# A one-layer language-model tower: attention with tiled fp32 products, rotation after the transpose, layer norms applied on ScalarE

## The diff under test

Attention is rewritten. Weight products (`queries_keys_values`, `projection`) are plain fp32, one matmul where there were three. Each head has 32 columns: queries are divided by their norm, staged with a swapped copy of their halves, transposed four heads at a time, and multiplied by a cos/sin table on the way from PSUM. Scores use row strips of 32 partitions, one for each key head; values use column strips of 32. The norm of the keys (and the factor 1/4) goes into the exponential as its scale. The normalised rows of both inner layer norms are written by ScalarE. The order of gathers, of the w1 split and of the DMA loads changes too. The expert slots are as before.

```diff
 # PE
-                    nc.tensor.matmul(o, kpad[:, a, g, :], qT[:, a, g // 2, :], start=True, stop=False)
-
-                    nc.tensor.matmul(o, cb[:, B_ID:B_ID + P], cb[:, B_MASK:B_MASK + REP * P],
+                    r = slice(HP * g, HP * g + HP)
+                    nc.tensor.matmul(bank(S_BANK + g), kT[r, a, :], qT[r, a, :], start=True, stop=False)
+                for g in range(KVH):
+                    nc.tensor.matmul(bank(S_BANK + g), cb[:, B_ID:B_ID + P], cb[:, B_MASK:B_MASK + REP * P],
                                      start=False, stop=True).then_inc(scores_ready, 1)
...
-                    ins = nc.tensor.matmul(bank(V_BANK), vz[:, p % 2, a, g * P:(g + 1) * P], prob[:, a, g, :],
-                                           start=(g == 0), stop=(g == KVH - 1))
+                    ins = nc.tensor.matmul(ps[HP * g:HP * (g + 1), V_BANK, :], vz[:, p % 2, a, HP * g:HP * (g + 1)],
+                                           prob[:, a, g, :], start=True, stop=True)
...
-                    last = split_product(ps[:, QKV_BANK + a, 0:QKV],
-                                         [(xT_hi[:, k, a, :], xT_lo[:, k, a, :]) for k in range(KC)],
-                                         [(wq_hi[:, k, :], wq_lo[:, k, :]) for k in range(KC)])
-                    last.then_inc(qkv_ready, 1)
+                    for k in range(KC):
+                        last = nc.tensor.matmul(ps[:, QKV_BANK + a, 0:QKV], xT[:, k, a, :], wq[:, k, :],
+                                                start=(k == 0), stop=(k == KC - 1))
+                last.then_inc(qkv_ready, 1)
...
 # the order of one turn on PE
                 q_transposes(i, 0)
                 k_transposes(i)
...
-                scores(i, 0, range(0, 2))
+                scores(i, 0)
                 if live(i - 1):
                     output_transposes(i - 1)
-                if live(i + 1) and i >= 1:
+                if live(i + 1):
                     queries_keys_values(i + 1)
-                scores(i, 0, range(2, KVH))
+                q_transposes(i, 1)
+                values(i, 0)
+                scores(i, 1)
...
 # ACT
                     nc.scalar.activation(prob[:, a, g, :], bank(S_BANK + g), ACT.Exp,
-                                         scale=float(HD) ** -0.5).then_inc(probs_ready, 1)
+                                         scale=rn[:, p % 2, c:c + 1]).then_inc(probs_ready, 1)
...
+            def normalised(p):
...
+                    nc.scalar.activation(xn[:, p % 2, a, :], h[:, 2 * p + a, :], ACT.Identity,
+                                         bias=nmr2[:, a:a + 1], scale=rstd2[:, a:a + 1]).then_inc(xn_ready, 1)
...
+            for c in range(PIECES):
+                high_weights(c)
+            normalised(0)
+            attention_input(0)
...
 # POOL, in the loop
-                    nc.gpsimd.tensor_tensor(qcos[:], qcos[:], qsin[:], ALU.add).then_inc(rope_added, 1)
...
-                    nc.gpsimd.tensor_tensor(q_lo, q_n, q_hi[:, :, 0].bitcast(F32),
-                                            ALU.subtract).then_inc(q_low_ready, 1)
...
 # DVE
-                V.tensor_tensor(dst, ps[:, n, :].rearrange("p (k a t) -> p k a t", k=KC, a=2), hi.bitcast(F32),
-                                ALU.subtract).then_inc(done, 1)
...
-                V.tensor_tensor(heads(qcos[:]), heads(qk_ps), cos, ALU.mult).then_inc(rotation_steps, 1)
...
+            def stage_queries(p):
...
+                V.tensor_tensor(q_rows[:, b, :, :, 0:16], q_ps, bc(rn_v, HD, 3), ALU.mult).then_inc(q_staged, 1)
+                V.tensor_tensor(q_rows[:, b, :, :, 16:24], q_ps[:, :, :, 8:16], bc(rn_v, HD // 2, 3),
+                                ALU.mult).then_inc(q_staged, 1)
+                V.tensor_tensor(q_rows[:, b, :, :, 24:32], q_ps[:, :, :, 0:8], bc(rn_v, HD // 2, 3),
+                                ALU.mult).then_inc(q_staged, 1)
...
+            def rotate_queries(p, a):
...
+                V.tensor_tensor(qT[:, a, :].rearrange("p (j t) -> p j t", j=REP),
+                                ps[:, T_BANK, :].rearrange("p (j t) -> p j t", j=REP), turn,
+                                ALU.mult).then_inc(q_rotated, 1)
...
             for step in range(8):
                 embedding_norms(0, step)
+            for c in range(PIECES):
+                low_weights(w1_f, c, c + 1)
```

More of the change, by code:

```diff
@@ L121, in attention_moe_program @@
         inv = sb("inv", [P, 2 * (HEADS + KVH)])
[L122 to L129, removed]
+        rn = sb("rn", [P, 2, 2 * (HEADS + KVH)])
+        kcos = sb("kcos", [P, 2, KVH, HD])
+        ksin = sb("ksin", [P, 2, KVH, HD])
+        qst = sb("qst", [P, 2, 2, HEADS * HP])
+        kst = sb("kst", [P, 2, 2, KVH * HP])
+        vz = sb("vz", [P, 2, 2, KVH * HP])
+        kT = sb("kT", [P, 2, P])
+        qT = sb("qT", [P, 2, REP * P])
         prob = sb("prob", [P, 2, KVH, REP * P])
@@ L361, in gather @@
                     compute_op=ALU.add).then_inc(done, 16)
[L363 to L382, removed]
+            def words(p):
+                for t in (2 * p, 2 * p + 1):
+                    pool.wait_ge(positions_in[max(n for n, (a, b) in enumerate(POS) if a <= t)], 16)
+                    gather(t, w_word, widx, words_added[t])
+            def segments(p):
+                for t in (2 * p, 2 * p + 1):
+                    pool.wait_ge(words_added[t], 16)
+                    gather(t, w_seg, sidx, segments_added[t])
@@ L384, in power, with embedding_power @@
             def power(out_ap, in_ap, done):
                 nc.gpsimd.tensor_tensor(out_ap, in_ap, half[:, 0:2], ALU.pow).then_inc(done, 1)
-            def embedding_power(p, steps):
-                pool.wait_ge(embedding_steps, LN_STEPS * p + steps)
+            def embedding_power(p):
+                pool.wait_ge(embedding_steps, LN_STEPS * p + 5)
                 power(rstd[:], var_e[:], rstd_ready)
-            embedding_power(0, 5)
-            for t in range(2, 4):
-                segments(t)
@@ L396, in _, with attention_power, expert_power @@
-            embedding_power(0, 14)
-            nc.gpsimd.memset(kpad[:].bitcast(F32), 0.0).then_inc(kpad_vz_ready, 1)
-            embedding_power(1, 5)
+            def attention_power(p):
+                pool.wait_ge(embedding_steps, LN_STEPS * p + 14)
+                if p >= 1:
+                    pool.wait_ge(xn_ready, 2 * p)
+                power(rstd2[:], var_e[:], rstd2_ready)
+            def expert_power(p):
+                pool.wait_ge(x2_steps, 5 * (p + 1))
+                if p >= 1:
+                    pool.wait_ge(x2_ready, 2 * p)
+                power(rstd3[:], var3[:], x2_rstd_ready)
@@ new lines, in scatter @@
+            def scatter(p):
+                pool.wait_ge(dest_ready, p + 1)
+                pool.wait_ge(x2_ready, 2 * (p + 1))
+                for t in (2 * p, 2 * p + 1):
+                    for k in range(TOPK):
+                        nc.gpsimd.indirect_dma_start(
+                            out=x_rows, out_offset=bass.IndirectOffsetOnAxis(ap=dest[:, t, k:k + 1], axis=0),
+                            in_=rows[:, t % (2 * RBUF), :], in_offset=None).then_inc(rows_sent[p % RBUF], 16)
+            pool.wait_ge(word_ids_in, 16)
@@ L400, in _ @@
+            words(0)
+            nc.gpsimd.memset(half[:], -0.5).then_inc(half_ready, 1)
+            words(1)
+            pool.wait_ge(seg_ids_in, 16)
+            segments(0)
             nc.gpsimd.memset(vz[:], 0.0).then_inc(filled, 1)
@@ L403, in _ @@
             nc.gpsimd.memset(pad_rows[:, D + 1:ROW], 0.0).then_inc(filled, 1)
-            embedding_power(1, 14)
+            segments(1)
             pool.wait_ge(filled, 4)
[L406 to L423, removed]
-                    nc.gpsimd.tensor_tensor(qcos[:], qcos[:], qsin[:], ALU.add).then_inc(rope_added, 1)
[L425 to L431, removed]
-                    nc.gpsimd.tensor_tensor(q_lo, q_n, q_hi[:, :, 0].bitcast(F32),
-                                            ALU.subtract).then_inc(q_low_ready, 1)
-                for t in later:
-                    segments(t)
-                if live(i - 2):
[L437 to L447, removed]
@@ new lines, in _ @@
+            nc.gpsimd.memset(vz_v[:, :, :, :, HD:HD + 1], 1.0).then_inc(vz_ready, 1)
+            pool.wait_ge(half_ready, 1)
+            embedding_power(0)
+            words(2)
+            attention_power(0)
+            segments(2)
+            embedding_power(1)
+            words(3)
+            attention_power(1)
+            segments(3)
+            for i in range(PAIRS):
+                if live(i - 2):
+                    expert_power(i - 2)
+                if live(i + 2):
+                    embedding_power(i + 2)
+                later = range(4 + 2 * i, 6 + 2 * i) if i < 2 else ()
+                for p in later:
+                    words(p)
+                if live(i + 2):
+                    attention_power(i + 2)
+                for p in later:
+                    segments(p)
```

(200 more changed lines are left out.)

393 lines of the change are left out of this document (142 added, 251 removed).

## The program it belongs to

```python
h = layernorm(W_word[x] + W_pos + W_seg[seg]) * gamma + beta
# attention on x = layernorm(h)
q, k, v = x @ Wq.T, x @ Wk.T, x @ Wv.T                   # 16, 4 and 4 heads of 16
q = q / (norm(q) + 1e-6);  k = k / (norm(k) + 1e-6)      # per head
q = q * cos + rotate_half(q) * sin;  k = k * cos + rotate_half(k) * sin
attn = softmax(where(causal, q @ k.T / 4, -inf))
h = h + (attn @ v) @ Wproj.T
# experts on x = layernorm(h)
top2 of x @ W_gate + b_gate
h = h + sum over the two of score * (relu(x @ W1[e] + b1[e]) @ W2[e] + b2[e])
```

## The kernel as it stood

| | before |
|---|---|
| median of three runs | 347.62 us |
| profiled execution, its time | 346.41 us |
| profiled execution, span | 344.6 us |
| TensorE busy | 249.5 us (72%), 1474 matmuls |
| VectorE busy | 240.6 us (70%), 774 instructions |
| ScalarE busy | 137.0 us (40%), 279 instructions |
| GpSimd busy | 168.4 us (49%), 154 instructions |
| mean granted TensorE clock | 0.925 |
| chain that ended last | TensorE 37%, VectorE 21%, GpSimd 14%, DMA 12%, issue 10%, ScalarE 4% |

### Its profile

How to read it: one execution, slowest core, us unless ns; L and a number is a source line. 1 busy time by engine, 2 the same in 40 slices (tenths; PEclk the granted TensorE clock), 3 DMA queues, 4 the chain that set the end, 5 groups by cost and what they waited for, 6 DMA issues and landing times.

```text
span 344.6 us, 6015 instructions
## 1 busy us (share of the span) xinstructions
PE 249.5 (72%) x1474; PEld 188.9 (55%) x1474; DVE 240.6 (70%) x774; ACT 137.0 (40%) x279; POOL 168.4 (49%) x154
## 2 busy tenths in 40 slices
PE   0006585899989989899899897601999999999000
PEld 0005442566748547466475654500999999999000
DVE  0366639295997987969869425684688888888285
ACT  1002154757465665575567652100343344443000
POOL 3777545565558768484343505173145454545200
PEclk9999899899999999999999999855799999999855
DMA  6453238421213218320010105355145443442397
GB/s 208 71 120 124 30 73 239 132 31 18 30 16 77 47 16 264 90 61 33 0 62 0 63 0 192 116 168 140 49 114 147 139 140 104 144 125 75 116 353 268
DMA packets 30654, 36.13 MB, mean 105 GB/s; under 512 B 3999, under 2 KB 28321, under 8 KB 30369
## 3 DMA queue, kind: packets, MB, share of 16 engines
q1 hardware_dynamic: 17968, 18.94, 18.7%
q0 software_dynamic: 8016, 12.63, 15.4%
q10 hardware_dynamic: 4640, 4.21, 3.7%
HBM read 23.26 MB, written 13.42 MB: 106 GB/s over the span
## 4 chain that ended last, share of the span: by engine, by line
PE 37%; DVE 21%; POOL 14%; DMA 12%; issue 10%; ACT 4%; SPq 1%; DVEq 0%; POOLq 0%; ACTq 0%
PE ps L469 8%; PE ps L471 7%; PE ps L470 7%; POOL x_rows L445 6%; PE ps L534 6%; POOL h L358 5%; DMA raw<-y_rows 4%; PE ps L682 3%; DMA h<-w_word,widx 3%; DMA h<-w_seg,sidx 3%; PE ps L703 2%; DVE bn L955 2%; POOL qst L432 1%; DVE h L974 1%; ACT qst L747 1%
## 5 line engine op out<-in xcount | busy, mean ns | idle before, releaser
L534 PE MATMUL ps<-prob,vz 128*128 128x512 f32 x128 | 63.2, 614 | 6.0 <-ACT prob L769 5.8
L451 POOL DMA_INDIRECT y_rows<-yd,to_row x39 | 38.2, 980 | 47.8 <-DVE yd L1303 45.0
L445 POOL DMA_INDIRECT x_rows<-rows,dest x32 | 35.2, 1101 | 29.6 <-DVE dest L1137 21.1
L747 ACT ACTIVATE xT_hi<-ps 128x256 fp32r<-128x256 f32 (+1 forms) x47 | 19.8, 421 | 72.5 <-PE ps L682 43.1
L534 PEld LDWEIGHTS ps<-prob,vz 128*128 128x128 f32 x128 | 22.7, 193 | 25.0 <-ACT prob L769 12.5
L769 ACT ACTIVATE prob<-ps 128x512 f32<-128x512 f32 x64 | 34.7, 599 | 3.4 <-PE ps L521 3.4
L519 PE MATMUL ps<-qT,kpad 128*128 128x512 f32 x64 | 31.5, 546 | 4.8 <-ACT kpad L747 2.3
L358 POOL DMA_INDIRECT h<-w_word,widx x16 | 25.5, 1593 | 8.8 <-DMA h<-w_pos 5.3
L358 POOL DMA_INDIRECT h<-w_seg,sidx x16 | 25.2, 1575 | 5.2 <-issue 3.1
L469 PE MATMUL ps<-w_hi,xT_hi 128*128 x78 | 26.2, 335 | 0.7 <-ACT xT_hi L747 0.7
L682 PE MATMUL ps<-cf,vz 128*128 128x128 f32 x78 | 16.2, 294 | 13.3 <-DMA vz<-x_rows 13.2
(11 more groups left out here) (141 smaller groups left out, 702.6 us busy)
## 6 DMA issues: line engine op xcount, KB each, us to landing
vz<-x_rows SPq DMA_DIRECT2D x39, 129.0 KB, 2.2
raw<-w SPq DMA_DIRECT2D x4, 1024.0 KB, 7.5
raw<-y_rows SPq DMA_DIRECT2D x16, 256.0 KB, 5.4
prob<-b SPq DMA_DIRECT2D x2, 1024.0 KB, 7.2
out<-h ACTq DMA_DIRECT2D x8, 256.0 KB, 5.4
h<-w_pos SPq DMA_DIRECT2D x3, 512.0 KB, 3.6
x_rows<-pad_rows ACTq DMA_DIRECT2D x1, 903.0 KB, 5.4
y_rows<-yd,to_row POOLq DMA_INDIRECT x39, 3.1
```

The source lines that it names most:

```text
L445: nc.gpsimd.indirect_dma_start(out=x_rows, out_offset=bass.IndirectOffsetOnAxis(ap=dest[:, t, k:k + 1], axis=0), in_=rows[:, t % (2 * RBUF ...
L451: nc.gpsimd.indirect_dma_start(out=y_rows, out_offset=bass.IndirectOffsetOnAxis(ap=to_row[:, t:t + 1], axis=0), in_=slot_y[:, n, :], in_of ...
L534: ins = nc.tensor.matmul(bank(V_BANK), vz[:, p % 2, a, g * P:(g + 1) * P], prob[:, a, g, :], start=(g == 0), stop=(g == KVH - 1))
L747: nc.scalar.activation(out_ap, in_ap, ACT.Copy).then_inc(done, 1)
```

## Forecast, written ahead of the run

It took VectorE and the serial handoffs of a pair to set the loop's new period; 348 - 32 (loop) + 4 (opening) gave about 320 us, range 302 to 338, faster 0.87.

## On the chip

Run time went up by 1.6%.

The changed kernel takes 352.74 us (median of 4 runs, 349.9 to 354.76), the kernel before 347.0 us in the same job. The ratio is 1.016 (95% interval 1.0116 to 1.0205): about 1.6% slower.

The account below looks back on a forecast made before the run.

Parts of the forecast that it names:

- strips run side by side: Attention loop, TensorE: four value products overlap in column strips, a pair pays about 1.7 us instead of 6.9, 5.2 less.
- The adverse case I had named: Attention loop: strips run one after another, TensorE needs about 3 us more a pair, kernel about 372 us; slower 0.10.
- TensorE would fall from 21 to about 15 us a turn: Attention loop: overlapping value products save 5.2 us a pair, ten fewer transposes 1.1; scores and weight products counted as even.
- VectorE and the serial handoffs of a pair set the new period: Attention loop: VectorE falls from about 19 us a pair to 16; period 18 to 18.5 us, 4 less, times eight: 32.
- the turn before: Attention loop before the change: chain of waits returns to the same rotation after 22.5 us (116.03 to 138.55).
- the forecast gain: Attention loop: 4 us less for each of eight pairs of sequences, 32 us in all.
- The opening was forecast 4 us later: Ahead of the loop: the w1 split, four pieces on ScalarE and four on VectorE, costs about 4 us.

Follow-up runs that it names:

- the three edits: Changed kernel plus seven filler products a turn, w1 load and split back in the loop, old order behind the loop: 347.75 us, ratio 0.9996 to the kernel before.

## Afterwards

### Why the prediction was wrong

The main cause: the change shortened the work of the engines, but the loop is a ring of handoffs between in-order engines, and the new order put waits into it. On ScalarE the copy that frees the values' bank (`yd`) stood behind normalised rows that wait for VectorE: in the first turns for their statistics, later for a small step queued behind the expert routing. With that copy moved ahead, and nothing else, the kernel took 345.67 us instead of 352.74, a ratio of 0.9927 to the kernel before instead of 1.016; in the traces 5.4 of the 5.7 us won stand in the first three turns. In the settled turns (pairs 3 to 7) another wait of 1.95 us, for the copy of the expert rows (`x2T`), came first. The waits also cost TensorE its full clock: 0.86 of it from 90 to 114 us, 1.00 before.

- That strips run side by side was right. Four fp32 products of 512 columns take 1.07 us together as score products and 1.06 as value products, where one took 0.86 before. So a pair pays 2.1 us for its values, where 1.7 was forecast and 6.9 stood before. The Trainium skill, "TensorEngine Tiling (Array Packing)", Key Properties, says that different tiles can load weights and multiply in parallel; the trace agrees. The adverse case I had named, strips one after another at 372 us, did not come; the kernel got slower in a way I had not listed.
- That TensorE would fall from 21 to about 15 us a turn was right in work and wrong in time. At half clock in part of each turn it is busy 21.30 us of 24, or 18.4 a turn of 20.7. With filler products in the gap, the w1 split and the tail's order as before and `yd` moved ahead, at full clock, it is 21.51 of 24, which is 17.0 of a 19.0 us turn with 1.5 us of filler in it: 15.5.
- The step that failed is "VectorE and the serial handoffs of a pair set the new period; I expect 18 to 18.5 us, 4 less, times eight: 32 us". I summed what each engine has to do and took a number a little above the fullest. VectorE set nothing: it was busy 17.05 us of 24, or 14.7 of a turn of 20.7. The loop gave 5.0 us. Two things are wrong in it. The first is the turn. Followed through the order of the programs, one at full clock has the norms, four exponentials, a copy, the gate, the ranking, the rows and the `yd` copy in series, and TensorE waits in it. With the gap filled by idle products and the tail and w1 orders of before, turns at full clock still took 20.0 to 20.2 us, and 20.3 on average; with `yd` moved ahead as well it was 19.0 on average, close to the forecast, and the kernel took 340.28 us. The second is the turn before, read off one place as 22.5 us. The settled turns were 21.6 on average and all eight took 165.8 us, 20.7 each, so even turns of 18 to 18.5 us would have saved 18 to 22 us and not 32. About a third of the forecast gain was never there.
- I gave the clock no term at all. It fell after each of the waits of 1.95 us in the settled turns, and the output projection took 3.10 us at half clock, 1.73 at full. Adding 1.5 us of useless products to each turn made the kernel about 5 us faster by the ratios (1.0013 instead of 1.016). This term follows from the waits: with the wait for `yd` cut from 2.60 to 0.19 us the clock stayed at 1.00 from 65 to 72 us, where it had been 0.53. With `yd` ahead alone the waits for `x2T` stayed, and so did the half clock behind them (0.83 from 90 to 190 us, 0.85 as changed).
- The opening was forecast 4 us later and was 2.2 us later. With the w1 load and split put back in the loop the opening gained about 2 us, the loop took 5.8 us longer, and the kernel took 354.77 us. The early split is no loss.
- The stretch from the loop's end to the first expert slot was missing from the sum. It grew by 7.3 us, from 31.4 to 38.7. With the old order of TensorE's and ScalarE's work there, 2.9 us came back (ratio 1.0055). Of the other 4.4 us, 2.1 stand in the last projection, fp32 at half clock, 3.8 us against 1.7 for the split fp32r one of before. Where the rest is was not tested.

What stays open: no run moved the `x2T` copy, which stands behind the exponentials on ScalarE, so what the wait of 1.95 us costs without filler is not known. The loop at 19.0 us a turn has filler and still waits; how far the routing, whose bank the next query transposes share, holds it was not tried.

### What to carry to other kernels

Busy time taken off engines shortens a software-pipelined loop only as far as the ring of handoffs shrinks; before forecasting a turn, write down one full turn in each engine's program order and follow the waits, with special care for a copy that frees a bank and stands behind something that waits for a slower engine. A faster TensorE that now waits some microseconds in each turn may lose its full clock and pay nearly double for what follows (here 3.10 us for a projection of 1.73), so price its matmuls at both clocks. Sum the stretches ahead of and behind the loop too: there is little left to overlap with, and a slower product or a changed order there can show in full.

### What the runs showed of the hardware

A short wait in each turn went together with a lost clock. In the changed kernel TensorE was busy 2.05 us from 119 to 123 us with the clock still at 1.00, and the clock then fell to 0.50 until past 129 us; the average from 90 to 114 us was 0.86. The kernel before, whose longest wait from 90 to 190 us was 1.0 us, had 1.00 there. The length of the last wait alone does not decide. With `yd` moved ahead, a wait of 1.79 us that ended at 65.1 us left the clock at 1.00. With the three edits, waits of 1.53 us left it at 1.00 at 126.5 and 167.8 us, and one of the same length, at 146.4 us, stood in a stretch that fell to 0.50: the projection behind it took 3.05 us, 1.89 behind the others.

A wide step on GpSimd had slowed VectorE. In the kernel before, an addition of 128x640 on GpSimd (1.53 us) overlapped a VectorE instruction with two inputs in SBUF:

```profile
95.20 1.53 POOL L424 TENSOR_TENSOR qcos<-qcos,qsin 128x640 f32<-128x640 f32 x1 [0.36 <-DVE qsin L1019]
...
95.34 1.68 DVE L980 SCALAR_TENSOR_TENSOR h<-h,rstd,bet 128x256 f32<-128x256 f32 x1
...
97.05 0.47 DVE L980 SCALAR_TENSOR_TENSOR h<-h,rstd,bet 128x256 f32<-128x256 f32 x1
```

The same VectorE instruction took 1.68 us beside it and 0.47 us alone: five and five of the ten cases from 66 to 190 us, 1.08 on average. With the addition gone it takes 0.48 us in all ten cases of that stretch, so ten of them keep VectorE busy for 4.4 us instead of 10.8. The Trainium skill, "SBUF — State Buffer", section "SBUF: two separate sides", says that VectorE and GpSimd share a pair of ports under an exclusive lock, and that a VectorE instruction with two SBUF inputs can be the one that waits; the trace agrees. I had not counted this saving. Whether it brought time was not tested; VectorE did not set the turn.

The norm of the keys in the exponential's scale had a price. An exponential of 128x512 on ScalarE took 0.599 us on average with the constant scale of before and 0.685 with the scale read from a tile (48 of them from 66 to 190 us in each kernel), 0.7 us a pair; no run tried this alone.
